# Scores and masks in four column tiles of TensorE's array, and an order of work that keeps to one division

**Profiler page.** One profiled execution on the slowest core, in us unless ns is written; L12 is line 12 of the kernel. 1 busy time (PEld: TensorE's weight loads), 2 busy tenths in 40 slices (PEclk: granted clock), 3 DMA queues, 4 the chain that ended last, 5 costly groups with the idle time before them and its releaser, 6 DMA issues.

```text
span 1373.7 us, 22507 instructions
## 1 busy us (share of the span) xinstructions
PE 1315.7 (96%) x8310; PEld 678.8 (49%) x8310; DVE 1094.7 (80%) x2242; ACT 792.5 (58%) x1691; POOL 471.4 (34%) x499
## 2 busy tenths in 40 slices
PE   7689899999999999999999999999999999999977
PEld 6455455454545554444355565555553445533345
DVE  5799889888887988787548988898888888896156
ACT  5346567765555556556775455545457665577821
POOL 2954535444342233320014566233420022300145
PEclk9779999999999999999999999999999999999989
DMA  4723222212101101010023221111101010000000
GB/s 103 185 69 93 67 66 78 55 41 53 40 5 35 32 16 32 9 29 5 25 63 85 55 70 37 29 31 39 32 9 28 24 32 12 13 2 1 9 12 16
DMA packets 56905, 56.18 MB, mean 41 GB/s; under 512 B 10062, under 2 KB 50384, under 8 KB 56784
## 3 DMA queue, kind: packets, MB, share of 16 engines
q1 hardware_dynamic: 55496, 53.66, 14.5%
q10 hardware_dynamic: 1300, 1.08, 0.3%
HBM read 37.55 MB, written 16.78 MB: 40 GB/s over the span
## 4 chain that ended last, share of the span: by engine, by line
PE 83%; DVE 10%; POOL 3%; issue 2%; ACT 1%; DMA 1%; ACTq 0%; SPq 0%; POOLq 0%; DVEq 0%
PE bank L891 18%; PE bank L870 16%; PE bank L852 16%; PE bank L903 12%; PE bank L1023 5%; PE bank L963 4%; DVE piece_max L1267 3%; PE bank L856 2%; PE bank L873 2%; PE bank L971 2%; PE bank L1014 1%; PE bank L898 1%; PE bank L985 1%; DVE c_mem L1347 1%; DVE c_mem L1339 1%
## 5 line engine op out<-in xcount | busy, mean ns | idle before, releaser
L1167 ACT ACTIVATE prob<-bank 128x512 f32<-128x512 f32 (+3 forms) x1280 | 610.2, 539 | 302.4 <-PE bank L870 164.2
L1267 DVE TENSOR_REDUCE piece_max<-bank 128x1 f32<-128x512 f32 (+3 forms) x1120 | 699.6, 664 | 70.1 <-PE bank L852 39.6
L852 PE MATMUL bank<-k_mem,q_mem 96*128 96x512 bf16 (+3 forms) x1280 | 396.9, 352 | 8.3 <-DVE piece_max L1267 6.9
L870 PE MATMUL bank<-q_mem,k_mem 99*128 99x512 bf16 (+3 forms) x1280 | 390.5, 351 | 3.5 <-DMA q_mem<-max_rows 1.6
L891 PE MATMUL bank<-prob,V 128*32 128x512 f32 (+3 forms) x2560 | 300.8, 542 | 2.0 <-ACT prob L1167 0.5
L852 PEld LDWEIGHTS bank<-k_mem,q_mem 96*128 96x128 bf16 x1280 | 122.3, 98 | 185.7 <-issue 103.8
L870 PEld LDWEIGHTS bank<-q_mem,k_mem 99*128 99x128 bf16 x1280 | 121.1, 98 | 180.7 <-issue 97.8
L1475 POOL TENSOR_TENSOR c_mem<-c_mem 128x256 f32<-128x256 f32 (+2 forms) x74 | 84.6, 1143 | 360.5 <-DVE c_mem L1351 360.5
L873 PE MATMUL bank<-mask_kq,ident_h 128*128 128x128 bf16 x512 | 105.0, 220 | 0.0
L856 PE MATMUL bank<-mask_qk,ident_h 128*128 128x128 bf16 x512 | 101.1, 224 | 0.0
L891 PEld LDWEIGHTS bank<-prob,V 128*32 128x32 f32 x2560 | 50.6, 108 | 99.6 <-issue 78.3
(11 more groups left out here) (174 smaller groups left out, 1409.3 us busy)
## 6 DMA issues: line engine op xcount, KB each, us to landing
parts_dram<-a_mem SPq DMA_DIRECT2D x13, 512.0 KB, 3.5
q_mem<-parts_dram SPq DMA_DIRECT2D x32, 192.0 KB, 3.0
k_mem<-parts_dram SPq DMA_DIRECT2D x32, 192.0 KB, 3.5
q_mem<-parts_dram SPq DMA_DIRECT2D x32, 128.0 KB, 3.1
k_mem<-parts_dram SPq DMA_DIRECT2D x32, 128.0 KB, 3.5
c_mem<-in_L_attn_x SPq DMA_DIRECT2D x30, 128.0 KB, 2.0
out<-c_mem SPq DMA_DIRECT2D x30, 128.0 KB, 1.7
a_mem<-in_L_attn_x SPq DMA_DIRECT2D x13, 256.0 KB, 3.0
```

What stands on the lines that cost most here:

```text
L852: m = pe.matmul(o, q_rows(u)[0:TERM_ROWS, h, i * P:(i + 1) * P], k_rows(k0 // CHUNK, g)[0:TERM_ROWS, h, k0 % CHUNK:k0 % CHUNK + keys], sta ...
L870: mm = pe.matmul(b[:, off:CHUNK], k_rows(j // TPC, g)[:, h, (j % TPC) * P:(j % TPC + 1) * P], q_rows(u)[:, h, off:CHUNK], start=True, stop ...
L1167: act.activation(prob[:, n % NP, off:CHUNK], bank_of("st", n)[:, off:CHUNK], ACT.Exp, scale=SCALE).then_inc(drained("st", n)[0], 1)
L1267: dve.tensor_reduce(piece_max[:, u % 2, h0:h0 + len(heads), slot], src.rearrange("p (h k) -> p h k", k=keys), AX.X, ALU.max).then_inc(drai ...
```

**Starting point.**

| | us | share of the span |
|---|---|---|
| profiled execution | 1375.57 | |
| its span | 1373.7 | |
| TensorE busy | 1315.7 | 96% |
| VectorE busy | 1094.7 | 80% |
| ScalarE busy | 792.5 | 58% |
| GpSimd busy | 471.4 | 34% |
| TensorE in the chain that ended last | | 83% |
| VectorE in the chain that ended last | | 10% |

**Computes.**

```python
h = layernorm(x)
q, k, v = rope(split(h @ Wq.T + bq)), rope(split(h @ Wk.T + bk)), split(h @ Wv.T + bv)
att = softmax(where(causal, q @ k.T / 4, -inf))
x = x + merge(att @ v) @ Wo.T + bo
h = fp4(layernorm(x))
x = x + fp4(silu(h @ fp4(w_gate).T) * (h @ fp4(w_up).T)) @ fp4(w_down).T
```

**Modification.** The scores of both kinds are issued as four products of 32 output partitions each, with 32 columns of the stationary operand; the masks as well, each only as wide as its 32 rows or keys need. Each product has its own weight load. In the rehearsal a change of the division costs 96 ns, a value step loses its fixed 235 ns (26 remain), and a job that keeps the present division is taken as if it had been ready 2000 ns earlier. Inputs, terms and results of the computation are the same.

```diff
@@ -23,6 +23,8 @@
 TERM_ROWS = sum(terms for _, terms in RUNS) * HD
 ROWS = TERM_ROWS + SPLIT
 GROUP = 4
+
+COLUMNS = 32
 NGROUPS = HEADS // GROUP
 MASKED = -1.0e30
 LN_EPS = 1e-5
@@ -40,8 +42,9 @@
 
 
 
+
 HANDOVER_NS = dict(pe=195, act=200, dve=145, pool=150, sp=0, aq=0)
-DMA_TURN_NS, DMA_NS, DMA_KB_PER_NS, PV_TURN_NS = 460, 1500, 0.2, 235
+DMA_TURN_NS, DMA_NS, DMA_KB_PER_NS, DIVIDE_NS, BESIDE_NS = 460, 1500, 0.2, 96, 2000
 SOONER_NS = dict(a=0, w=0, xn=10000, s=200, st=0, pv=-100, place=1000, norm=200, c=(0, -2000), tile=1000)
 
 
@@ -96,12 +99,15 @@
         self.moved = max(self.moved, self.engine_free[queue]) + kbytes / DMA_KB_PER_NS
         self.end[name] = self.moved + DMA_NS
 
-    def step(self, engine, name, ns, after=(), shares=False):
-
-        yield engine, list(after), None
-        self.do(engine, name, ns, after, shares)
-
-    def do(self, engine, name, ns, after=(), shares=False):
+    def step(self, engine, name, ns, after=(), shares=False, divided=False):
+
+
+        yield engine, list(after), None, divided
+        self.do(engine, name, ns, after, shares, divided)
+
+    def do(self, engine, name, ns, after=(), shares=False, divided=False):
+        if engine == "pe" and divided != self.divided:
+            ns, self.divided = ns + DIVIDE_NS, divided
         since = self.running[4] if self.running else 0.0
         begin = max([self.engine_free.get(engine, 0.0), since] + [self.end[a] for a in after])
         if shares and self.begun.get("pool", 0.0) <= begin < self.engine_free.get("pool", 0.0):
@@ -111,16 +117,16 @@
         self.engine_free[engine] = begin + ns
         self.end[name] = begin + ns + HANDOVER_NS[engine]
 
-    def through(self, use, ns, engine, drain_ns, after=(), drain_after=(), first=None):
-
-        yield "pe", list(after), lambda: self.spare
+    def through(self, use, ns, engine, drain_ns, after=(), drain_after=(), first=None, divided=False):
+
+        yield "pe", list(after), lambda: self.spare, divided
         b = min(self.spare, key=lambda b_: self.bank_free[b_])
         self.spare.remove(b)
         self.bank[use], self.turn[use] = b, self.turns[b]
         self.turns[b] += 1
         free = ("bank", b, self.turn[use])
         self.end[free] = self.bank_free[b]
-        self.do("pe", use, ns, [*after, free])
+        self.do("pe", use, ns, [*after, free], divided=divided)
         self.start(self.drain(use, b, engine, drain_ns, drain_after, first), self.running[1])
 
     def drain(self, use, b, engine, ns, after, first):
@@ -151,6 +157,8 @@
     def goes(self, job):
         ready = self.ready(job)
         sooner = job[1]() if callable(job[1]) else job[1]
+        if job[3][0] == "pe" and self.divided == job[3][3]:
+            sooner += BESIDE_NS
         return max(ready, self.engine_free.get(job[3][0], 0.0)), ready - sooner
 
     def run(self, over=lambda: False):
@@ -351,7 +359,7 @@
             yield from plan.wait([("deal q", u, len(RUNS) - 1), ("deal k", u, len(RUNS) - 1)] + ([("place", u - 2, 2)] if u >= 2 else [])
                                  + ([("drain", "s1", n - S_IN_FLIGHT)] if n >= S_IN_FLIGHT else []))
             yield from plan.through(("s1", n), 0.428 * len(heads) * keys + 59 * len(heads) * masked,
-                                    "dve", 66 + 1.04 * len(heads) * keys, [("masks",)], [])
+                                    "dve", 66 + 1.04 * len(heads) * keys, [("masks",)], [], divided=True)
             if n == final_piece[u]:
                 plan.start(rehearse_placing(u), SOONER_NS["place"])
 
@@ -379,15 +387,15 @@
                 yield from plan.wait([("place", u, 2), ("key ones", c)] + room
                                      + ([("drain", "st", n - ST_IN_FLIGHT)] if n >= ST_IN_FLIGHT else []))
                 yield from plan.through(("st", n), 0.43 * (CHUNK - off) + 59 * (j >= c * TPC), "act",
-                                        52 + 0.833 * (CHUNK - off), [("place", u, 2)], room)
+                                        52 + 0.833 * (CHUNK - off), [("place", u, 2)], room, divided=True)
 
     def rehearse_values():
         for m, (u, j, off) in enumerate(steps):
             k, g = units[u]
             of = k - k % NCHUNKS + j // TPC
-            yield from plan.step("pe", ("pv", m), 1.67 * (CHUNK - off) + PV_TURN_NS,
+            yield from plan.step("pe", ("pv", m), 1.67 * (CHUNK - off) + 26,
                                  [("drain", "st", GROUP * m + 3), ("drain", "v", (of * TPC + j % TPC) // PAIR)]
-                                 + ([("o copy", u - 1)] if j == 0 and u else []))
+                                 + ([("o copy", u - 1)] if j == 0 and u else []), divided=True)
             if m == final_step[u]:
                 yield from plan.step("act", ("o copy", u), 493, [("pv", m)] + ([("oT", u - 1)] if u else []))
                 plan.start(rehearse_normalising(u), SOONER_NS["norm"])
@@ -848,12 +856,15 @@
                         at.wait_ge(constants_made, 3)
                     b = take("s1", n)
                     for j, h in enumerate(heads):
-                        o = b[:, j * keys:(j + 1) * keys]
-                        m = pe.matmul(o, q_rows(u)[0:TERM_ROWS, h, i * P:(i + 1) * P],
-                                      k_rows(k0 // CHUNK, g)[0:TERM_ROWS, h, k0 % CHUNK:k0 % CHUNK + keys],
-                                      start=True, stop=not masked)
-                        if masked:
-                            m = pe.matmul(o[:, keys - P:keys], ident_h[:, :], mask_qk[:, :], start=False, stop=True)
+                        for q0 in range(0, P, COLUMNS):
+                            m = pe.matmul(b[q0:q0 + COLUMNS, j * keys:(j + 1) * keys],
+                                          q_rows(u)[0:TERM_ROWS, h, i * P + q0:i * P + q0 + COLUMNS],
+                                          k_rows(k0 // CHUNK, g)[0:TERM_ROWS, h, k0 % CHUNK:k0 % CHUNK + keys],
+                                          start=True, stop=not masked)
+
+                        for q0 in range(0, P if masked else 0, COLUMNS):
+                            m = pe.matmul(b[q0:q0 + COLUMNS, (j + 1) * keys - P + q0:(j + 1) * keys],
+                                          ident_h[:, q0:q0 + COLUMNS], mask_qk[:, q0:P], start=False, stop=True)
                     m.then_inc(filled("s1", n)[0], 1)
 
             def probabilities():
@@ -867,10 +878,14 @@
                         at.wait_ge(key_ones_loaded[j // TPC], 16)
                         masked = j >= c * TPC
                         b = take("st", n)
-                        mm = pe.matmul(b[:, off:CHUNK], k_rows(j // TPC, g)[:, h, (j % TPC) * P:(j % TPC + 1) * P],
-                                       q_rows(u)[:, h, off:CHUNK], start=True, stop=not masked)
-                        if masked:
-                            mm = pe.matmul(b[:, off:off + P], ident_h[:, :], mask_kq[:, :], start=False, stop=True)
+                        for k0 in range(0, P, COLUMNS):
+                            first = (j % TPC) * P + k0
+                            mm = pe.matmul(b[k0:k0 + COLUMNS, off:CHUNK], k_rows(j // TPC, g)[:, h, first:first + COLUMNS],
+                                           q_rows(u)[:, h, off:CHUNK], start=True, stop=not masked)
+
+                        for k0 in range(0, P if masked else 0, COLUMNS):
+                            mm = pe.matmul(b[k0:k0 + COLUMNS, off:off + k0 + COLUMNS], ident_h[:, k0:k0 + COLUMNS],
+                                           mask_kq[:, 0:k0 + COLUMNS], start=False, stop=True)
                         mm.then_inc(filled("st", n)[0], 1)
 
             def values():
@@ -888,7 +903,7 @@
                         at.wait_ge(o_copied, u)
                     for h in range(GROUP):
                         v0 = (g * GROUP + h) * VW
-                        mm = pe.matmul(O[32 * h:32 * h + 32, off:CHUNK], V[:, of % V_SLOTS, j % TPC, v0:v0 + 32],
+                        mm = pe.matmul(O[COLUMNS * h:COLUMNS * (h + 1), off:CHUNK], V[:, of % V_SLOTS, j % TPC, v0:v0 + 32],
                                        prob[:, (GROUP * m + h) % NP, off:CHUNK],
                                        start=(j == 0), stop=(m == final_step[u]), skip_group_check=True)
                     mm.then_inc(pv_added, 1)
```

More of the change, by code:

```diff
@@ L79, in __init__ @@
         self.spare, self.bank_free = list(banks), {b: 0.0 for b in banks}
-        self.jobs, self.now, self.running, self.moved = [], 0.0, None, 0.0
+        self.jobs, self.now, self.running, self.moved, self.divided = [], 0.0, None, 0.0, False
     def start(self, job, sooner=0.0):
-        self.jobs.append([self.now, sooner, job, (None, [], None), 0.0])
+        self.jobs.append([self.now, sooner, job, (None, [], None, False), 0.0])
     def wait(self, names=(), until=None):
-        yield None, list(names), until
+        yield None, list(names), until, False
     def load(self, queue, name, kbytes, after=()):
-        yield queue, list(after), None
+        yield queue, list(after), None, False
```

(4 more changed lines are left out.)

**Forecast.** It took TensorE, busy 96% of the span, as the bound: 70 us saved around value steps less 42 us paid by whole-array work, 28 us net, with 2 us counted lost; 1,348 us predicted, range 1,312 to 1,386 us.

**Outcome.** Faster: a run takes 3.1% less time than it did.

The changed kernel took 1332.71 us (median of 4 runs, 1329.79 to 1335.37) against 1375.57 us before (median of 4 runs): a ratio of 0.969, with a 95% interval of 0.9667 to 0.9712, or some 43 us. The forecast was 1,348 us.

What follows compares the result with a forecast made beforehand.

Steps and rivals of the forecast that it cites:

- a loss that did not come: Four-fold instructions and later transposes: 2 us counted as lost there.
- TensorE bounds the kernel, so its time reaches the end: TensorE's stream in the attention: busy 96% of the span, 83% of the last chain; time taken out mostly reaches the end.
- Entering and leaving the four tiles around a value step costs 0.22 us: Around each 512-column value step: entering and leaving the division costs about 0.22 us, 70 us over 320 steps, which goes away.
- The forecast's two readings, 0.15 and 0.09 us: Around the value step: 0.15 us of the short step not streaming, another 0.09 us ahead of it.
- Whole-array work pays instead: Transposes, projections, feed-forward: about 300 groups merge into some 190, paying 42 us, so 28 us net.
- A weight load and its product need 13 ns: Four-fold instructions: a load and its product take about 13 ns, four pairs 52 ns, so nearly free.
- a pack of masks is bound by issue at 52 ns: Mask packs in four tiles: issue of four load-product pairs takes 52 ns, just below the 60 ns of a mask.
- narrower masks bring little: Masks cut to the width their rows or keys need: little gain, no figure given.
- The way to the slow side: Issue falls behind: 65 ns more per mask pack and 128-column score, 1,280 add 83 us, about 1,430 us; slower 0.20.
- A preference for the present division merges stretches: Order of whole-array work: with the 2 us preference, about 300 groups merge into an estimated 190.

**Why the forecast had the right side and fell short of the gain.**

The main cause is shown: TensorE bounds the kernel, each change of the array's division stops its stream for about 0.1 us, and the changed kernel makes 354 changes where the old one made 686. With every engine's instructions in the new order, whole-array scores (696 changes) took 1373.7 us, and scores and masks in four tiles, with the masks as wide as before (354 changes), 1342.0 us: 31.7 us for the division alone, of which the granted clocks of the two (0.985 and 0.987) could hold some 3 us at most. Narrowing the masks then gave the other 9 to 11 us, down to 1332.7 us. The forecast was 1,348 us, 27 us under the time before, where some 43 us were measured. Most of the missing 16 us are the narrower masks, for which it counted nothing; some 4 us are a larger saving of changes than it counted, and 2 us a loss that did not come.

- *TensorE bounds the kernel, so its time reaches the end.* This held. Its busy time fell by 49.2 us (1315.7 to 1266.5 us) and the span by 46.1 us, while its idle time went from 58.0 to 61.1 us.
- *Entering and leaving the four tiles around a value step costs 0.22 us, 70 us in 320 steps.* The price held, the number of steps did not. A 512-column score took 0.31 instead of 0.22 us ahead of a value step, and a 512-column step 1.00 instead of 0.86 us with a change behind it, 0.23 us together. (The forecast's two readings, 0.15 and 0.09 us, add up to 0.24 us, not to its 0.22.) But the value product was not the only work in four tiles: the transposes of the row maxima, with 12 columns, are issued to tiles of 32 columns as well, and with them the old kernel had 343 such stretches, not 320. The Trainium skill says in TensorEngine Tiling (Array Packing), section Tiling Modes, under Key Properties, that changing the mode, and not just the tile, drains the engine. The trace agrees: from tile to tile within one mode the gap is gone (mask to value step 0.15 us before, 0.04 us after).
- *Whole-array work pays instead, in some 190 merged stretches, which leaves 28 us net.* The mechanism was right and the size a little off: there are 177 stretches, at 0.11 us into them and about 0.15 us out. That makes 166 stretches fewer where the forecast had 130. With the masks kept wide the net was 31.7 us, less than these prices would give for 166; why the rest does not reach the end was not tried.
- *A weight load and its product need 13 ns, so that four-fold instructions are nearly free but a pack of masks is bound by issue at 52 ns, and narrower masks bring little.* The first half held, the second is the step that failed. With wide masks in four tiles a pack took 0.06 us, as the single whole-array mask did, and a 512-column score 0.22 us in both divisions. But a pack of masks is not bound by issue at 52 ns: by the records the four products of a 512-column score, each with a load of its own, start about 3 ns apart and those of a value step's first pass 6 to 7 ns, and with the masks narrowed the next pack starts 0.03 us after the pack of masks. The 13 ns had been read from a value step whose second pass starts 0.13 us after its first. The narrow masks were worth 9.3 us by the medians. The Trainium skill's TensorE: Matmul & The Clock Gate, section Measured speedup vs the span model, puts each further tile of a pack some 4 ns behind the one before. The trace agrees within its digits: a pack of four 512-column scores spans 0.39 us where one product has a mean of 0.381 us.
- *The way to the slow side was issue that cannot keep up, 65 ns more for each pack of masks and each 128-column score, 1,430 us in all.* It did not come: with 10,752 products more, a score of 128 columns in four tiles takes 0.06 us and one of 512 columns 0.22 us, as whole-array scores do.
- *A preference for the present division merges stretches.* The forecast gave this a number of changes only. It is also where the gain is made: four tiles in the old order still change the division 528 times and took 1367.6 us, while the new order without the tiles took 1373.7 us. Neither part brings more than 8 us alone; together they bring 43.

What a count of changes does not give is the waiting that an order brings. With a preference of 500 ns (422 changes) the kernel took 1383.9 us, more than before. Against the changed kernel that is 51 us: TensorE idled 89.0 us in place of 61.1 us, and its granted clock was 0.977 in place of 0.987, by an estimate from the two up to 14 us of the span; 68 changes more fit the small rest. With whole-array scores that same order took 1404.0 us against 1373.7 us for the 2,000 ns order, both with 696 changes. So the order has a cost of its own of 30 us there, and the order that was chosen happens to have none against the old one; the forecast had no term for this, and that it did not need one is luck. Which choice of the rehearsal makes the poorer order wait was not tried, nor was a rehearsal that takes the transposes of the maxima for the four-tile work that they are.

**What to carry to other kernels.**

Where one product in a stream runs in column tiles and TensorE is the bound, look at the start-to-start distances around it: about 0.1 us at each change of division is worth more than the product's own tuning when it comes hundreds of times. Dividing its neighbours too costs nothing in streaming, but pays only if the fixed order also keeps undivided work together; count the changes in the order before building it, by the tile that each product is issued to: here the transposes with 12 columns were four-tile work too, and counting them as whole-array work gave 640 changes where there were 686. Then read TensorE's idle time beside its busy time, since an order with fewer changes can lose more by waiting than it saves.

**What was not expected of the hardware.**

- Four products of 32 columns with four weight loads of their own take the engine as long as one product of 128 columns, down to packs of 0.06 us. After packs of unequal widths (masks of 32 to 128 columns) the next pack starts after 0.03 us, as its products start in the tiles that are free first; its last product starts 0.06 us after the 128-column mask (709.78 and 709.84 us by the records). That fits the narrower masks being worth half of their columns only, but no run separates it. The next row set, of the kernel after, shows the order of starts: the four products of the second score start in two pairs, with a mask product between them.

```profile
709.96 0.23 PE L887 MATMUL bank<-mask_kq,ident_h 128*32 128x32 bf16 x3
709.99 0.34 PE L883 MATMUL bank<-q_mem,k_mem 99*32 99x384 bf16 x2
710.00 0.22 PE L887 MATMUL bank<-mask_kq,ident_h 128*32 128x128 bf16 x1
710.03 0.35 PE L883 MATMUL bank<-q_mem,k_mem 99*32 99x384 bf16 x2
```

- The doubled instruction stream (22,507 to 43,992) moved 2.44 MB of instructions in place of 1.08 MB, and TensorE's idle time grew by only 3 us.
- The granted clock differed with the order of the work: 0.987 in the changed kernel, 0.977 with the 500 ns preference, where it dipped to 0.97 in stretches in which TensorE was busy 95 of 100 us instead of 99.
